# A routed two-layer network on one core: second-layer weights addressed in place, and the last tile in quarters

## What was changed

`w2s` and its copies are gone. TensorE reads the experts' numbers into its own registers (`load_experts`, six at a time), works out four offsets for each tile, and `down` takes its moving operand from `w2` at a register's offset. For the last tile alone, the four quarters of `up` write four PSUM banks and are signalled one by one, gelu takes them one by one, and `down` does too. `w2` is declared flat, in SBUF and on the host.

```diff
--- before.py
+++ after.py
@@ -80,7 +80,7 @@
         ct = sb("ct", [P, B, S])
         mk = sb("mk", [P, B, S], U8)
         w1 = sb("w1", [P, E, F + FC])
-        w2 = sb("w2", [P, E, F])
+        w2 = sb("w2", [P, E * F])
         b2 = sb("b2", [P, E, D])
 
         wm_wr_sb = sb("wm_wr_sb", [P, D + E])
@@ -191,7 +191,6 @@
         hln = [sb(f"hln{u}", [P, D]) for u in range(UN)]
         htt = [sb(f"htt{u}", [P, P]) for u in range(UN)]
         w1s = [sb(f"w1s{u}", [P, F + FC]) for u in range(UN)]
-        w2s = [sb(f"w2s{u}", [P, F]) for u in range(STEP)]
         act = [sb(f"act{u}", [P, F]) for u in range(UN)]
         oidx = [sb(f"oidx{u}", [P, 1], I32) for u in range(NO)]
         ob = [sb(f"ob{u}", [P, D]) for u in range(NO)]
@@ -271,7 +270,6 @@
         tile_in = [sem(f"tile_in{u}") for u in range(STEP)]
         normed_t = sem("normed_t")
         w1_staged = sem("w1_staged")
-        w2_staged = sem("w2_staged")
         staged = sem("staged")
         t_turned = sem("t_turned")
         t_up = sem("t_up")
@@ -288,6 +286,10 @@
         def row_of(s):
 
             return (s // STEP, s % STEP) if s < NA else ((s - NA) // STEP, (s - NA) % STEP)
+
+        def up_bank(s, c):
+
+            return (bank[4], bank[0], bank[1], bank[2])[c] if s == TILES - 1 else up_ps[s % UN]
 
         block = stack.enter_context(nc.Block(no_gpsimd_drain=True))
 
@@ -309,7 +311,7 @@
                             ("mask", 3), ("cn", 2), ("ct", 3), ("cn", 3)]:
                 load_in(what, i)
             sp.dma_start(w1[:, :, :], w_1).then_inc(w_in, 16)
-            sp.dma_start(w2[:, :, :], w_2).then_inc(w_in, 16)
+            sp.dma_start(w2[:, :], w_2).then_inc(w_in, 16)
             sp.dma_start(b2[:, :, :], b_2.partition_broadcast(P)).then_inc(w_in, 16)
 
             sp.wait_ge(consts, 1)
@@ -565,9 +567,12 @@
                     sc.wait_ge(dn_done, s - (UN - 1))
                 for c in range(FC):
                     cs = slice(P * c, P * c + P)
-                    last = nc.scalar.activation(act[u][:, cs], up_ps[u][:, cs], ACT.Gelu,
+                    if s == TILES - 1:
+                        sc.wait_ge(up_done, TILES + c)
+                    last = nc.scalar.activation(act[u][:, cs], up_bank(s, c)[:, cs], ACT.Gelu,
                                                 bias=w1s[u][:, F + c:F + c + 1])
-                last.then_inc(gelu_done, 1)
+                    if s == TILES - 1 or c == FC - 1:
+                        last.then_inc(gelu_done, 1)
 
             norm_tile(0)
             for s in range(TILES + 1):
@@ -829,17 +834,12 @@
                                                ALU.add).then_inc(staged, 1)
 
             def stage_weights(s):
-                v = s % STEP
                 e = experts[row_of(s)[1]]
 
                 if s >= UN:
                     dve.wait_ge(gelu_done, s - (UN - 1))
                 nc.vector.tensor_copy(w1s[s % UN][:, :],
                                       w1[:, bass.ds(e, 1), :].rearrange("p o f -> p (o f)")).then_inc(w1_staged, 1)
-                if s >= STEP:
-                    dve.wait_ge(dn_done, s - (STEP - 1))
-                nc.vector.tensor_copy(w2s[v][:, :],
-                                      w2[:, bass.ds(e, 1), :].rearrange("p o f -> p (o f)")).then_inc(w2_staged, 1)
 
             def finish(s):
                 u, v, w = s % UN, s % STEP, s % NO
@@ -1112,23 +1112,42 @@
                     pe.wait_ge(gelu_done, s - (UN - 1))
                 for c in range(FC):
                     cs = slice(P * c, P * c + P)
-                    last = nc.tensor.matmul(up_ps[u][:, cs], w1s[u][:, cs], htt[u][:, :], start=True, stop=True)
-                last.then_inc(up_done, 1)
+                    last = nc.tensor.matmul(up_bank(s, c)[:, cs], w1s[u][:, cs], htt[u][:, :], start=True, stop=True)
+                    if s == TILES - 1 or c == FC - 1:
+                        last.then_inc(up_done, 1)
+
+            experts = []
+
+            def load_experts(s):
+
+                table_row = (e_ai if s < NA else e_i)[0:1, row_of(s)[0], 0:STEP]
+                if s == NA:
+                    pe.wait_ge(tables_b, 1)
+                _, values = nc.values_load_multi_w_load_instructions(
+                    table_row, engines=(mybir.EngineType.PE,), min_val=0, max_val=E - 1,
+                    skip_runtime_bounds_check_because="experts are sums of seven comparisons")
+                experts[:] = values
 
             def down(s):
                 u = s % UN
+                e = experts[row_of(s)[1]]
+                offsets = [pe.snap(e * F + P * c) for c in range(FC)]
                 pe.wait_ge(gelu_done, s + 1)
-                pe.wait_ge(w2_staged, s + 1)
                 if s == 2:
                     pe.wait_ge(counts_read, 2)
                 if s >= UN:
                     pe.wait_ge(tile_done, s - (UN - 1))
                 for c in range(FC):
                     cs = slice(P * c, P * c + P)
-                    last = nc.tensor.matmul(dn_ps[u][:, 0:D], act[u][:, cs], w2s[s % STEP][:, cs], start=(c == 0),
-                                            stop=(c == FC - 1))
+                    if s == TILES - 1:
+                        pe.wait_ge(gelu_done, TILES + c)
+                    last = nc.tensor.matmul(dn_ps[u][:, 0:D], act[u][:, cs], w2[:, bass.ds(offsets[c], P)],
+                                            start=(c == 0), stop=(c == FC - 1))
                 last.then_inc(dn_done, 1)
 
+            pe.wait_ge(tables_a, 1)
+            load_experts(0)
+            pe.wait_ge(w_in, 48)
             for s in range(TILES + 2):
                 if s < TILES:
                     turn(s)
@@ -1136,6 +1155,8 @@
                     up(s - 1)
                 if s >= 2:
                     down(s - 2)
+                    if 2 < s <= TILES and s - 1 < TILES and row_of(s - 1)[1] == 0:
+                        load_experts(s - 1)
 
 
 def kernel(x, ctx_1024, mask_BxSxS2_bk1, g_xattn, g_ffn, L0_xattn_W_merge, L0_xattn_b_merge, L0_ffn_Wr, L0_ffn_W1,
@@ -1155,7 +1176,7 @@
         "gates_b": np.concatenate([lay(g_xattn), lay(g_ffn), lay(L0_xattn_b_merge)]),
         "wm_wr": np.concatenate([lay(L0_xattn_W_merge, 1, 0), lay(L0_ffn_Wr)], axis=1),
         "w_1": np.concatenate([lay(L0_ffn_W1, 1, 0, 2), lay(np.asarray(L0_ffn_b1).reshape(E, FC, P), 2, 0, 1)], axis=2),
-        "w_2": lay(np.asarray(L0_ffn_W2).reshape(E, FC, P, D), 2, 0, 1, 3).reshape(P, E, F),
+        "w_2": lay(np.asarray(L0_ffn_W2).reshape(E, FC, P, D), 2, 0, 1, 3).reshape(P, E * F),
         "b_2": lay(L0_ffn_b2),
     }
     nc = bacc.Bacc("TRN2", target_bir_lowering=False, num_devices=1)
```

## What the kernel has to compute

```python
x = x + tanh(g_xattn[0]) * xattn(ctx, ctx, layernorm(x), mask, W_merge, b_merge)
h = layernorm(x)                                # 4096 tokens x 128
p = softmax(h @ Wr)                             # 8 experts
e = argmax(p)                                   # one for each token
y = gelu(h @ W1[e] + b1[e]) @ W2[e] + b2[e]     # 128 -> 512 -> 128
out = x + tanh(g_ffn[0]) * max(p) * y
```

## The kernel as it stood

| | before |
|---|---|
| time, median of 3 runs (lowest to highest) | 151.91 us (151.3 to 152.03) |
| profiled execution, its own time | 153.42 us |
| its span in the trace | 151.7 us |
| TensorE busy, matmuls | 129.6 us (85%) |
| VectorE busy | 117.7 us (78%) |
| ScalarE busy | 112.3 us (74%) |
| GpSimd busy | 94.3 us (62%) |
| TensorE busy in 100 to 120 us of the span | 20.00 us of 20.00 |
| ScalarE, VectorE busy there | 17.62 us, 16.87 us |
| granted TensorE clock there | 1.00 |

### One profiled run, no edit

One profiled execution on the slowest core, in us unless ns is written; L12 is line 12 of the kernel. 1 busy time (PEld: TensorE's weight loads), 2 busy tenths in 40 slices (PEclk: granted clock), 3 DMA queues, 4 the chain that ended last, 5 costly groups with the idle time before them and its releaser, 6 DMA issues. The chain is left out here.

```text
span 151.7 us, 4096 instructions
## 1 busy us (share of the span) xinstructions
PE 129.6 (85%) x1077; PEld 119.8 (79%) x1077; DVE 117.7 (78%) x542; ACT 112.3 (74%) x382; POOL 94.3 (62%) x129
## 2 busy tenths in 40 slices
PE   0887839989999989515999999999999999999990
PEld 0254539888889877414999999999999999999980
DVE  0757397899889899969998978878888888888620
ACT  3586576898999674334778888888888888888750
POOL 7788674347877777778732865555555555555563
PEclk9999986999999999975599999999999999999999
DMA  3899999995111111116431322222222222210100
GB/s 116 253 347 406 427 435 433 439 342 110 41 55 41 51 59 54 56 57 142 111 75 58 86 77 73 71 73 74 59 69 67 66 72 64 71 36 18 35 27 5
DMA packets 12006, 19.54 MB, mean 129 GB/s; under 512 B 2225, under 2 KB 8884, under 8 KB 11344
## 3 DMA queue, kind: packets, MB, share of 16 engines
q1 hardware_dynamic: 9680, 14.92, 29.8%
q0 software_dynamic: 2304, 4.37, 8.7%
HBM read 14.36 MB, written 5.37 MB: 130 GB/s over the span
## 5 line engine op out<-in xcount | busy, mean ns | idle before, releaser
L447 POOL DMA_INDIRECT out<-ob,oidx x39 | 39.3, 1007 | 34.1 <-DVE ob L855 32.9
L568 ACT ACTIVATE act<-bank,w1s 128x128 f32<-128x128 f32 x156 | 44.6, 369 | 10.9 <-PE bank L1115 10.9
L1115 PE MATMUL bank<-htt,w1s 128*128 128x128 f32 x312 | 43.0, 283 | 0.0
L1128 PE MATMUL bank<-w2s,act 128*128 128x128 f32 x312 | 42.2, 279 | 0.3 <-ACT act L568 0.3
L411 POOL DMA_INDIRECT table<-rows,slot x32 | 32.7, 1021 | 13.4 <-issue 12.8
L1115 PEld LDWEIGHTS bank<-htt,w1s 128*128 128x128 f32 x312 | 39.6, 199 | 0.0
L1128 PEld LDWEIGHTS bank<-w2s,act 128*128 128x128 f32 x312 | 38.8, 196 | 0.5 <-ACT act L568 0.5
L837 DVE COPY w1s<-w 128x516 f32 x39 | 18.2, 467 | 10.2 <-ACT act L568 8.3
L552 ACT ACTIVATE hln<-hx 128x128 f32<-128x128 f32 x39 | 19.7, 506 | 1.4 <-DMA hx<-table 1.4
L841 DVE COPY w2s<-w 128x512 f32 x39 | 18.9, 485 | 0.0
L855 DVE SCALAR_TENSOR_TENSOR ob<-bank,gp,xz 128x128 f32<-128x128 f32 x39 | 13.3, 340 | 4.2 <-PE bank L1128 4.2
(11 more groups left out here) (136 smaller groups left out, 207.3 us busy)
## 6 DMA issues: line engine op xcount, KB each, us to landing
hx<-table SPq DMA_DIRECT2D x39, 67.0 KB, 2.2
w<-in_w SPq DMA_DIRECT2D x1, 2064.0 KB, 18.3
w<-in_w SPq DMA_DIRECT2D x1, 2048.0 KB, 22.1
xs<-in_x SPq DMA_DIRECT2D x1, 1024.0 KB, 9.0
ct<-in_ctx_t SPq DMA_DIRECT2D x1, 1024.0 KB, 12.1
cn<-in_ctx_n SPq DMA_DIRECT2D x1, 1024.0 KB, 14.0
out<-ob,oidx POOLq DMA_INDIRECT x39, 2.3
table<-zrow SPq DMA_DIRECT2D x1, 536.0 KB, 26.1
```

The costliest lines, as they stand in the source:

```text
L447: nc.gpsimd.indirect_dma_start(out=out, out_offset=bass.IndirectOffsetOnAxis(ap=oidx[u][:, 0:1].bitcast(U32), axis=0), in_=ob[u][:, :], in ...
L568: last = nc.scalar.activation(act[u][:, cs], up_ps[u][:, cs], ACT.Gelu, bias=w1s[u][:, F + c:F + c + 1])
L1115: last = nc.tensor.matmul(up_ps[u][:, cs], w1s[u][:, cs], htt[u][:, :], start=True, stop=True)
L1128: last = nc.tensor.matmul(dn_ps[u][:, 0:D], act[u][:, cs], w2s[s % STEP][:, cs], start=(c == 0), stop=(c == FC - 1))
```

## Forecast, written ahead of the run

TensorE was taken to set the pace from 80 us to the last tile, with the tile stage and its start unchanged; the earlier end gave 151.9 - 0.6 = 151.3 us, range 150.7 to 155.6.

## On the chip

Slower: a run takes 1.5% more time than it did.

The changed kernel took 154.2 us (median of 4 executions, 153.36 to 154.33), against 151.97 us before (median of 4). The ratio is 1.015, with a 95% interval of 1.0095 to 1.0205: in this comparison it is slower. The profiled execution took 154.17 us and its span is 152.5 us.

What follows compares the result with a forecast made beforehand.

Steps and rivals of the forecast that it cites:

- all register work on TensorE's queue hidden: Tile stage: four offsets a tile, register addresses in four matmuls and seven loads of six experts add no time.
- the loads in the same sentence: Tile stage: seven loads of six expert numbers, taken as hidden along with the offsets ahead of the gelu wait; cost nothing.
- the start of the tile stage: Start of the tile stage: change of nothing, as it begins on loads and routing.
- The strongest way to a slower kernel: Tile stage: TensorE's queue runs dry, 0.1 us per tile, 3.9 us over 39 tiles, about 155.2 us; slower overall 0.34.
- an end 0.51 to 0.6 us sooner: Last tile: gelu in quarters lets the last down start at 146.31, ending the kernel 0.51, up to 0.6 us sooner.
- the end of the sum: Kernel end: the last down's earlier start was taken to end the whole kernel 0.51 to 0.6 us sooner.
- Copies off VectorE: Tile stage: VectorE has room, so taking away its weight copies, 494 ns each, gives nothing by itself.

## Afterwards

### Why the prediction was wrong

**Main cause.** The kernel got slower because TensorE's queue now loads six expert numbers into registers, seven times among the tiles, and six of these loads leave TensorE without work. From the third tile's first layer to the last tile's it took 69.29 us instead of 68.14; with the seven loads left out (so that later tiles use the first six experts' weights) and all the offset work kept, it took 68.14 us again, and with all loads kept but moved ahead of the wait for gelu, 68.14 us too. To the start of the last store the change costs 73.26 - 72.25 = 1.01 us, or 0.7% of 151.9 us: 1.30 us lost by reading in place (73.55 us with that alone) less the 0.29 us that the quarters give back. That is about half of the 2.2 us of the first comparison; the rest is taken up under what stays open.

**Where the forecast failed.** The forecast of 151.3 us had all register work on TensorE's queue hidden, because the offsets come ahead of the wait for gelu, which is over 0.44 us before the second layer starts. For offsets and register-addressed matmuls that was right: an ordinary tile kept its 1.90 us. The step that failed is the one that put the loads in the same sentence. They do not stand ahead of that wait but behind the second layer's matmuls. The timeline of the changed kernel around its first gap, ScalarE's gelu and TensorE's weight loads:

```profile
83.27 1.14 ACT L572 ACTIVATE act<-bank,w1s 128x128 f32<-128x128 f32 x4 [0.22 <-PE bank L1115]
...
84.86 0.97 PEld L1144 LDWEIGHTS bank<-w,act 128*128 128x128 f32 x8
...
85.98 0.14 PEld L1105 LDWEIGHTS bank<-ident,hln 128*128 128x128 f32 x1
```

The gelu ended at 84.41 us (83.27 + 1.14); only then could the queue issue that tile's second layer and go on to the load. The next weight load was due 0.90 us behind 84.86, at 85.76 us, and started at 85.98 us. So the queue had 1.35 us and needed 1.57 us. At all six gaps it had 1.33 to 1.35 us and needed 1.48 to 1.59 us. The seventh load, which left no gap, fits this: it follows directly on a gapped tile, where TensorE was late already. There the gelu had ended at 97.93 us (96.78 + 1.15) and the next weight load was due at 99.46 us, so the queue had 1.53 us, and the weight load started on time. That the loads are what takes the time between is shown by leaving them out.

**A load by itself.** The changed kernel has one more such load, ahead of the first tile, where no second layer is issued beside it. The forecast put the start of the tile stage at nothing. In the changed kernel ScalarE's first normed rows and TensorE's next weight load are:

```profile
69.20 0.49 ACT L554 ACTIVATE hln<-hx 128x128 f32<-128x128 f32 x1 [1.01 <-DMA hx<-table]
...
70.03 0.18 PEld L1105 LDWEIGHTS bank<-ident,hln 128*128 128x128 f32 x1 [1.18 <-issue]
```

TensorE's weight loads pause 1.18 us here, and the profile names no instruction that ended the pause. It is 1.22, 1.18 and 1.18 us in three more traces with this load: of the kernel that only reads in place, of the one without the seven later loads, and of the changed kernel again; without the load it is 0.56 to 0.73 us. In these four the first turned matmul starts 0.86 to 0.92 us after ScalarE starts on the rows, against 0.63 to 0.64 us in the three traces without the load. In the fifth trace with it the rows came later, the pause was 1.35 us, and the matmul followed after 0.64 us. So the load with its waits took about 1.2 us of the queue, and where the rows are there early it delays the first turned matmul by 0.2 to 0.3 us. How much of that reaches the third tile was not measured.

The Trainium skill, in the page "Runtime: NRT & Kernel Launch", section "Instruction fetch mechanics", gives about 200 ns per register, even for a bulk load of registers; by the section "Terms" such loads come from device memory. Six of them would be an estimated 1.2 us. The pauses of 1.18 to 1.22 us agree with that, though these loads read SBUF.

**The strongest way to a slower kernel was named, and mis-sized.** As that way the forecast gave a queue that runs dry in every tile, at 0.1 us each for 3.9 us and 155.2 us. It ran dry in six places of 39 tiles, for 1.15 us in all.

**The last tile.** The forecast was an end 0.51 to 0.6 us sooner, as TensorE need not wait for all four quarters of gelu. TensorE and VectorE did that: in a kernel with the quarters alone VectorE began the last result 0.59 us sooner after the last tile's first layer (2.89 against 3.48 us). The last store began only 0.21 us sooner (3.90 against 4.11 us). The failed term is the end of the sum, which stopped at TensorE: GpSimd takes 0.97 us for a store and 0.30 us more until the next, 1.27 us in all, and two results 0.9 us apart can't both be stored at once. In the kernel before, the last two results and the last store are:

```profile
146.51 0.35 DVE L855 SCALAR_TENSOR_TENSOR ob<-bank,gp,xz 128x128 f32<-128x128 f32 x1 [1.37 <-PE bank L1128]
...
148.01 0.35 DVE L855 SCALAR_TENSOR_TENSOR ob<-bank,gp,xz 128x128 f32<-128x128 f32 x1 [1.08 <-PE bank L1128]
...
148.64 0.97 POOL L447 DMA_INDIRECT out<-ob,oidx  x1 [0.53 <-DVE ob L855]
```

The results were 1.50 us apart, and GpSimd had been idle for 0.53 us where 0.30 us is the least between two stores here, so only 0.23 us could be gained before that limit.

**Copies off VectorE.** They were forecast as worth nothing, and VectorE's busy time fell from 117.7 to 101.2 us while the ordinary tile stayed at 1.90 us: right.

**What stays open.** The first comparison measured 1.5% (0.95 to 2.05%), the path from the third tile on accounts for 0.7% and the load ahead of the tiles for at most 0.2% more, and a second comparison of the same two kernels measured 0.3% (-0.1 to 0.7%). Reading in place alone was measured at 1.3% (0.7 to 1.9%, four executions) where its path accounts for 0.9%. With the loads one step earlier the path from the third tile on is 0.2 us shorter than before, and the time was measured at 0.45% more (0.05 to 0.9%). What is left over moves from comparison to comparison, and the traces show where executions differ from each other: ahead of the tile stage, by up to 2.8 us between eight traces (74.31 to 77.10 us until the third tile). I take the rest for that spread; this is not shown, and the change may have a further part in it.

### What to carry to other kernels

Ask of every instruction that an engine's queue handles itself where it stands relative to the queue's last wait, since register work ahead of the wait is hidden by the wait and, behind the wait, work that the wait released must cover it. A load of registers belongs ahead of a wait that the queue would sit out anyway: here the same loads cost 1.15 us behind the second layer and nothing one step earlier. When the last steps of a pipeline are pulled together, follow the sum to the last engine of the chain: a store engine with a fixed time per store turns 0.59 us gained into 0.21 us.

### What the runs showed of the hardware

TensorE's granted clock falls to its lower level of 1.2 GHz between 20 and 27 us in six of the eight traces and stays at 2.4 GHz in the other two, with the same matmuls, and this is the larger part of the 2.8 us between them at the third tile. The windows of the changed kernel from 20 to 28 us (columns: stretch, length, busy time of PE, PEld, DVE, ACT and POOL, granted clock, DMA share, GB/s):

```profile
20.00:24.00 4.00, 2.57 (x14) 2.58 (x15) 3.40 (x19) 2.91 (x8) 3.67 (x5) 0.72 1.06 446
24.00:28.00 4.00, 4.00 (x32) 3.81 (x32) 2.92 (x17) 2.54 (x13) 1.94 (x4) 0.85 0.98 420
```

And the same windows of the kernel that only reads in place, whose work there is the same:

```profile
20.00:24.00 4.00, 3.17 (x29) 3.18 (x30) 3.93 (x20) 3.06 (x9) 3.16 (x5) 1.00 1.05 440
24.00:28.00 4.00, 3.75 (x34) 3.27 (x34) 3.84 (x21) 3.52 (x14) 1.86 (x3) 1.00 1.00 426
```

Eight score matmuls and eight mixing matmuls of the trace take 1.91 and 1.75 us in the first, and 1.06 us each in the second; the next merge matmuls start at 26.84 and 24.61 us. Of these 2.2 us 0.6 us lie ahead of the fall, as TensorE had taken up its work at 21.43 and 20.83 us, and 1.6 us go with the clock. In every trace TensorE had been idle for 2.76 to 3.52 us just before, but the length does not decide: behind 3.52 us idle the clock stayed up in the kernel without later loads and fell in the one with the quarters alone, and behind 2.76 us it fell too (the second trace of the kernel before). On this the Trainium skill says, in the page "TensorE: Matmul & The Clock Gate", section "What's actually happening", that the watch on activity runs freely and does not restart with the kernel; by that the same idle stretch can go either way from one execution to the next, and the traces agree. The clock is low once more at 68 to 70 us in every trace, and comes back between 73 and 77 us: with that the way from the first tile's first layer to the third's took 4.35 to 5.68 us.

A register's offset on the moving operand of a float32 matmul cost nothing that shows: 279 ns mean, as from a fixed address.
